# A fused macaron block (feed-forward, attention, feed-forward): one output product issued one step earlier

## The edit

Piece 4 of the output product moves from step 9 to step 8. Step 8 has a projection (the third k piece), so the code that places the pieces issues it behind the transposes of step 8 and ahead of that step's context product, on TensorE. On VectorE its addition to `x` moves from step 9 to step 8 as well, behind that step's `pt_lo`. The order of the fills, and with it the bank of each, is as it was. The waits of the piece (for `ctx_lo`, for `w_lo_o` and for its bank) go with it unchanged.

```diff
 QKV_FILLS = dict(zip((0, 2, 3, 4, 6, 7, 8, 10, 11, 12, 14, 15), QKV_ORDER))
-OUT_FILLS = {0: 0, 2: 1, 5: 2, 6: 3, 9: 4, 11: 5, 12: 6, 13: 7}
+OUT_FILLS = {0: 0, 2: 1, 5: 2, 6: 3, 8: 4, 11: 5, 12: 6, 13: 7}
 FILLS = []
 for _s in range(STEPS):
     if _s in QKV_FILLS:
```

## What the kernel has to compute

```python
x = x + 0.5 * ffn(layernorm(x), gate_up_proj, down_proj)    # 4 experts, silu(gate) * up
x = x + attn(layernorm(x), Wq, Wk, Wv, Wo)
x = x + 0.5 * ffn(layernorm(x), gate_up_proj, down_proj)

def attn(x, Wq, Wk, Wv, Wo):
    q, k, v = split_heads(x @ Wq), split_heads(x @ Wk), split_heads(x @ Wv)
    q, k = rope(q), rope(k)
    scores = einsum('bhqd,bhkd->bhqk', q, k) / sqrt(128)
    attn = softmax(where(causal, NEG_INF, scores))
    ctx = einsum('bhqk,bhkd->bhqd', attn, v)
    return ctx.transpose(0, 2, 1, 3).reshape(b, s, H * HD) @ Wo
```

## Where the time went without the edit

| | |
|---|---|
| median of 3 runs | 2140.13 us (2138.3 to 2140.7) |
| profiled execution, its own time | 2139.55 us |
| its span in the trace | 2137.8 us |
| mean granted TensorE clock | 0.983 of full speed |
| TensorE matmul (PE) busy | 2040.3 us, 95% |
| TensorE weight load (PEld) busy | 1903.0 us, 89% |
| VectorE (DVE) busy | 1663.1 us, 78% |
| ScalarE (ACT) busy | 1325.3 us, 62% |
| GpSimd (POOL) busy | 1099.6 us, 51% |

### One profiled run, no edit

The page is one execution under the profiler, slowest core; times in us unless marked ns, Lnnn a source line. Parts: engine busy times, 40 slices in busy tenths (PEclk is TensorE's granted clock), DMA queues, the critical chain, the costliest instruction groups (busy, mean ns, idle before and its releaser), DMA issues. The chain is left out here.

```text
span 2137.8 us, 48080 instructions
## 1 busy us (share of the span) xinstructions
PE 2040.3 (95%) x14448; PEld 1903.0 (89%) x14448; DVE 1663.1 (78%) x3908; ACT 1325.3 (62%) x3239; POOL 1099.6 (51%) x1080
## 2 busy tenths in 40 slices
PE   6849999999999999999999999999999999999868
PEld 6848999999999999999999999999999999998768
DVE  7856887777777887888777777788788877777676
ACT  6725666666666666666666666666666666666554
POOL 4436555555555555555555555555555555554143
PEclk9979999999999999999999999999999999999979
DMA  5562111111313111111312111111221111111064
GB/s 188 199 228 76 45 38 48 49 37 42 88 49 88 49 44 47 44 43 38 88 52 71 44 49 49 49 49 44 85 81 44 41 49 47 37 44 49 11 200 146
DMA packets 107682, 147.97 MB, mean 69 GB/s; under 512 B 10752, under 2 KB 71808, under 8 KB 106752
## 3 DMA queue, kind: packets, MB, share of 16 engines
q1 hardware_dynamic: 104768, 137.08, 22.7%
q10 hardware_dynamic: 2880, 10.49, 1.4%
HBM read 76.22 MB, written 20.97 MB: 45 GB/s over the span
## 5 line engine op out<-in xcount | busy, mean ns | idle before, releaser
L1031 ACT ACTIVATE probs<-ps_s,neg_max 128x512 f32<-128x512 f32 (+3 forms) x768 | 442.8, 585 | 243.7 <-DVE neg_max L1141 243.7
L1038 ACT ACTIVATE pt_hi<-ps_s 128x512 fp32r<-128x512 f32 (+3 forms) x768 | 349.2, 493 | 361.2 <-PE ps_s L1303 360.9
L1148 DVE TENSOR_TENSOR pt_lo<-ps_s,pt_hi 128x512 fp32r<-128x512 f32 (+3 forms) x768 | 403.2, 553 | 206.6 <-ACT pt_hi L1038 200.9
L963 POOL TENSOR_TENSOR qk_lo<-qk_raw,qk_hi 128x512 fp32r<-128x512 f32 x256 | 327.4, 1290 | 457.5 <-ACT qk_hi L1015 457.5
L1303 PE MATMUL ps_s<-idn,probs 128*128 128x128 f32 x2304 | 338.7, 274 | 2.5 <-ACT probs L1031 2.4
L1295 PE MATMUL ps_s<-qk_hi 128*128 128x512 f32 (+3 forms) x768 | 283.0, 368 | 1.9 <-DVE pt_lo L1148 1.0
L1314 PE MATMUL ps_c<-pt_hi,v_hi 128*128 128x512 f32 (+3 forms) x776 | 272.3, 351 | 11.5 <-DVE pt_lo L1148 11.5
L1303 PEld LDWEIGHTS ps_s<-idn,probs 128*128 128x128 f32 x2304 | 266.3, 140 | 16.9 <-ACT probs L1031 3.8
L1314 PE MATMUL ps_c<-pt_lo,v_hi 128*128 128x512 f32 (+3 forms) x776 | 268.8, 346 | 0.0
L1314 PE MATMUL ps_c<-pt_hi,v_lo 128*128 128x512 f32 (+3 forms) x776 | 268.6, 346 | 0.0
L1295 PE MATMUL ps_s<-qk_lo,qk_hi 128*128 128x512 f32 (+3 forms) x768 | 267.3, 348 | 0.0
(11 more groups left out here) (120 smaller groups left out, 5739.7 us busy)
## 6 DMA issues: line engine op xcount, KB each, us to landing
qk_raw<-rot SPq DMA_DIRECT2D x256, 128.0 KB, 2.3
qk_raw<-qk_raw SPq DMA_DIRECT2D x128, 128.0 KB, 2.2
raw_q<-in_L_attn_Wq_dram SPq DMA_DIRECT2D x34, 256.0 KB, 2.5
raw_k<-in_L_attn_Wk_dram SPq DMA_DIRECT2D x34, 256.0 KB, 2.5
raw_v<-in_L_attn_Wv_dram SPq DMA_DIRECT2D x33, 256.0 KB, 2.6
raw_o<-in_L_attn_Wo_dram SPq DMA_DIRECT2D x32, 256.0 KB, 2.7
x<-x SPq DMA_DIRECT2D x16, 512.0 KB, 3.8
ffn_x_in<-in_L_attn_x_dram ACTq DMA_DIRECT2D x10, 512.0 KB, 4.8
```

The source lines that it names most:

```text
L963: pool.tensor_tensor(qk_lo[:, kind, h, toks], qk_raw[:, kind, h, toks], f(qk_hi[:, kind, h, toks]), ALU.subtract).then_inc(qk_lo_done, 1)
L1031: act.activation(probs[:, s % 2, CH * c:CH * c + k], ps_s[:, score_bank(ci), 0:k], ACT.Exp, bias=neg_max[:, s % 4:s % 4 + 1], scale=-1.0 i ...
L1038: act.activation(pt_hi[i // 4][:, 4 * c:4 * c + k // P, P * (i % 4):P * (i % 4) + P], ps_s[:, score_bank(ci), 0:k].rearrange("p (j q) -> p ...
L1148: dve.tensor_tensor(pt_lo[i // 4][:, at[0], at[1]], ps_s[:, score_bank(ci), 0:k].rearrange("p (j q) -> p j q", q=P), f(pt_hi[i // 4][:, at ...
```

## Forecast, written ahead of the run

TensorE was taken to bound the attention stage: 59 us of added waiting gave 2199 us at an unchanged clock, and 26 us for clock falls in roughly half the pairs brought the forecast to 2224 us, range 2196 to 2250.

## On the chip

The changed kernel took 2247.63 us (median of 4 runs, 2246.42 to 2249.43), against 2140.41 us (4 runs) for the kernel before: a ratio of 1.05, with a 95% interval of 1.0484 to 1.0515. It is 5% slower. The profiled execution's span grew from 2137.8 to 2244.6 us, by 106.8 us, and its mean granted clock fell from 0.983 to 0.962.

What follows compares the result with a forecast made beforehand.

Steps and rivals of the forecast that it cites:

- Step 1: At the piece's new place in step 8, w_lo_o still lands near 1015.8, so TensorE stands for 2.5 us.
- Step 2: On TensorE behind the moved piece: 1.9 us added per pair, 59 us for 31 pairs, 2199 us at an unchanged clock.
- Step 3: Behind the new stop TensorE runs partly at 1.2 GHz, losing 1.7 us in roughly half of the pairs, 26 us.
- The case of a fall in every pair: TensorE's clock falls behind the new stop in every pair, not roughly half: 2252 us.
- The rival, weights ready in time: GpSimd reaches w_lo_o 2.4 us earlier relative to TensorE; both holes go, some 0.5 us per pair: 2125 us; no chance given.

## Looking back

### Why the prediction was right on the outcome and low on the clock

**The main cause.** In the new place the output piece comes before GpSimd has made `w_lo_o`, the low part of the new output weights, and TensorE stands for 2.46 us. It works in order, so context blocks and scores that had been running before the piece now wait behind it, and behind the stop TensorE's clock drops to 1.2 GHz for a while in every pair. Of the 107 us, 31 x 1.85 = 57 us are waiting and 31 x 1.59 = 49 us are the clock. Two runs show it: with the stop filled by matmuls the granted clock stayed at 1.00 and the kernel took 2199.05 us; with the weights made in step 6 instead of step 7 and the piece in the same new place, the kernel took 2113.28 us, against 2247.63 us for the change as made and 2140.41 us for the kernel before.

**Step 1, the piece would wait for `w_lo_o`: right.** In the kernel before, `w_lo_o` ended at 1015.83 and the piece started at 1015.96 in the pair that was read, with 31 short idle times of that kind. That is the sign that a place is set by its data. With the weights made earlier and the piece left in its old place, that idle time was gone, and the kernel took 2131.58 us. After the change the piece again starts 0.13 us behind `w_lo_o`, and TensorE stops for 2.46 us, where 2.5 was forecast.

**Step 2, 1.9 us of waiting per pair, 59 us in all: right.** With the stop filled by 18 matmuls whose result is overwritten, so that only the waiting was left, the pair grew by 1.85 us, 57 us in all, and the kernel took 2199.05 us; the forecast for an unchanged clock was 2199. The net is less than the stop's 2.46 us because two small holes went into it.

The Trainium skill ("TensorE: Matmul & The Clock Gate", "Step-by-step: what each phase is for") says that only weight loads are pulled ahead and that the matmuls themselves stay in program order. The trace agrees: in the changed kernel the last `pt_lo` that the context product needs ended at 998.25 + 1.27 = 999.52, 0.50 us after the start of the transposes, but its first matmul ran at 1002.57, 3.55 us after that start, and not ahead of the piece.

**Step 3, the clock falls in about half of the pairs, 26 us: the mechanism right, the count wrong.** The clock fell in all 31 pairs. Each fall cost 1.6 us (1.7 was forecast), so the term is 31 x 1.59 = 49 us and not 26. That is the 23 us by which the measured 2247.6 us lie above the forecast 2224. I had one case of a fall behind 2.8 us of idle time and no rate for 2.5 us; "roughly half" was a guess between none and all. (The same trace also had a stop of 2.17 us, in the last pair, with the clock at 1.00 in the 6 us behind it.) The case of a fall in every pair had been put at 2252, above the top of the stated range, 2250, and was the one that came. That the time lies inside the range, by 2.4 us, is luck: waiting and clock came to 57 and 49 us, where that case had counted 59 and 53.

The Trainium skill ("TensorE: Matmul & The Clock Gate", "What's actually happening") names two levels, 1.2 and 2.4 GHz, and says that rest is the slow state and that activity releases it. The trace agrees on the levels: a granted clock of 0.50 (1003.00 to 1005.00 in the changed kernel) and of 1.00, with 0.43 and 0.23 us between the starts of matmuls of 512 columns. It agrees on the release too: in the pair that was read, the spacing was back at 0.23 us by 1006.27, while TensorE was busy without a gap.

**The rival, weights ready in time, for 2125 us: did not occur, and was priced too high.** GpSimd's chain kept its distance from TensorE, 2.64 us before and 2.61 us after. Where the weights were made in step 6, with the piece in its new place, the pair took 57.09 us instead of 57.95, 0.86 us less and not the 0.5 us that had been counted, and the kernel 2113.28 us. The idle column had shown 0.29 us for the hole ahead of the context product; from start to start the transposes and the context product were 0.56 us apart, and the piece, with its data ready, started 0.03 us behind the start of the transposes.

### What to carry to other kernels

- Before moving work to an earlier place, find the wait that sets its present start: if it starts within some 0.1 us of the end of one of its inputs, an earlier place only moves the wait in front of other work. Here making the input earlier first turned the same move from +107 us into -18 us (2131.58 to 2113.28 us), and together with what the earlier input gave by itself it was -25 us.
- Price a new stop of TensorE twice, the waiting and the clock behind it (here 1.85 and 1.59 us per pair), and give the case "in every iteration" real weight, as a loop repeats the same stop. Look at the granted clock beside the busy share: PE showed 93% busy while it lost 49 us to the clock.
- Where two rows of waits name different releasers for one stop, take the one whose end lies just ahead of the restart.

### What the runs showed of the hardware that I had not expected

- Matmuls that compute nothing of use made the kernel 48.6 us faster (2247.63 to 2199.05 us), because they kept the clock at 1.00 through a wait of 2.46 us.
- A stop of 1.92 us dropped the clock in 12 of 31 like pairs, one of 2.46 us in 31 of 31. The last pair has a stop of 3.04 us in three kernels, and they differ: in the changed kernel the 6 us behind it ran at 0.72, in the two with the loop's stops filled or shortened at 1.00. Length alone does not decide; what else does was not tried.

The changed kernel, then the one with the stops filled and the one with them shortened, in the window behind that 3.04 us stop:

```profile
2101.77:2107.77 6.00, 6.00 (x24) 5.22 (x25) 2.04 (x7) 0.82 (x3) 0.00 (x0) 0.72 0.00 0
```

```profile
2054.95:2060.95 6.00, 5.99 (x31) 5.17 (x32) 3.10 (x10) 1.21 (x4) 0.00 (x0) 1.00 0.00 0
```

```profile
2069.76:2075.76 6.00, 6.00 (x31) 5.17 (x32) 3.11 (x10) 1.20 (x4) 0.00 (x0) 1.00 0.00 0
```
